# A two-layer graph attention kernel: swapping one PSUM copy and half of a softmax stage in ScalarE's order

**Profile.** How to read it: one execution, slowest core, us unless ns; L and a number is a source line. 1 busy time by engine, 2 the same in 40 slices (tenths; PEclk the granted TensorE clock), 3 DMA queues, 4 the chain that set the end, 5 groups by cost and what they waited for, 6 DMA issues and landing times. The chain is left out here.

```text
span 2322.3 us, 39366 instructions
## 1 busy us (share of the span) xinstructions
PE 2261.0 (97%) x13268; PEld 1875.6 (81%) x13268; DVE 1943.0 (84%) x5507; ACT 1213.1 (52%) x3474; POOL 980.6 (42%) x1146
## 2 busy tenths in 40 slices
PE   8999999999999999999999999999999999999986
PEld 5888888888888888888888888888888888888865
DVE  5579888889888889888888888898888898888886
ACT  5445555555555555546555546455555455555542
POOL 0153445443444543444543444533444533454423
PEclk9999999999999999999999999999999999999997
DMA  7333333333343333333333333333333333333321
GB/s 237 101 105 128 114 128 119 127 114 124 110 132 123 127 109 119 114 136 124 119 114 123 114 123 130 117 122 112 125 122 128 110 124 114 127 118 128 105 81 43
DMA packets 187305, 277.98 MB, mean 120 GB/s; under 512 B 24672, under 2 KB 122592, under 8 KB 182880
## 3 DMA queue, kind: packets, MB, share of 16 engines
q1 hardware_dynamic: 187104, 275.47, 35.7%
HBM read 166.54 MB, written 108.86 MB: 119 GB/s over the span
## 5 line engine op out<-in xcount | busy, mean ns | idle before, releaser
L1257 POOL TENSOR_TENSOR probs<-probs,rcp 128x512 f32<-128x512 f32 x256 | 290.7, 1152 | 932.4 <-DVE rcp L972 932.3
L737 ACT ACTIVATE probs<-probs,nmax 128x128 f32<-128x128 f32 x1024 | 397.3, 390 | 189.0 <-DVE nmax L962 188.7
L1032 DVE STREAM_TRANSPOSE x1n<-x1T 32x512 f32<-32x512 f32 x512 | 359.5, 702 | 7.6
L1265 POOL TENSOR_TENSOR x_lo<-xT_land,x_hi 128x512 fp32r<-128x512 f32 x124 | 169.1, 1395 | 339.7 <-ACT x_hi L691 339.7
L946 DVE SCALAR_TENSOR_TENSOR bias<-c_rows,a_c,ln_adj 128x128 f32<-128x128 f32 x128 | 136.3, 1122 | 156.5 <-ACT ln_adj L714 146.5
L962 DVE CUSTOM_DVE_ANT_0 probs<-bank,bias 128x128 f32<-128x128 f32 x1024 | 227.0, 285 | 2.8
L764 ACT ACTIVATE att<-att,stats 128x128 f32<-128x128 f32 x128 | 50.0, 391 | 326.6 <-DVE stats L1072 326.6
L222 PE MATMUL bank<-x_hi,wm_hi 128*128 128x512 f32 x512 | 209.6, 409 | 11.0 <-DVE x_lo L994 10.9
L222 PE MATMUL bank<-x_hi,wk_hi 128*128 128x512 f32 x512 | 205.4, 401 | 7.8 <-DVE x_lo L905 7.8
L749 ACT ACTIVATE x1n<-x1n,lnst 128x512 f32<-128x512 f32 x128 | 104.5, 816 | 197.4 <-POOL lnst L1278 197.4
L222 PE MATMUL bank<-wv_hi,x_hi 128*128 128x512 f32 x512 | 204.4, 399 | 2.8 <-ACT k_sb L721 2.8
(11 more groups left out here) (129 smaller groups left out, 5528.5 us busy)
## 6 DMA issues: line engine op xcount, KB each, us to landing
turn_dram<-turned SPq DMA_DIRECT2D x128, 512.0 KB, 2.6
probsT<-turn_dram SPq DMA_DIRECT2D x512, 128.0 KB, 2.6
out<-x1n SPq DMA_DIRECT2D x128, 256.0 KB, 2.0
xn<-in_x SPq DMA_DIRECT2D x126, 256.0 KB, 3.4
xT_land<-in_xT SPq DMA_DIRECT2D x31, 1024.0 KB, 7.2
adj_sb<-in_adj SPq DMA_DIRECT2D x32, 256.0 KB, 3.1
c_rows<-c_dram SPq DMA_DIRECT2D x32, 256.0 KB, 3.1
at_dram<-scratch SPq DMA_DIRECT2D x31, 256.0 KB, 2.0
```

What stands on the lines that cost most here:

```text
L737: op = nc.scalar.activation(probs[:, k, :], probs[:, k, :], ACT.Exp, bias=nmax[:, k:k + 1], scale=-1.0, accum_out=sums[:, k:k + 1])
L1032: op = nc.vector.transpose(x1n[b * BLK:(b + 1) * BLK, :, :] .rearrange("p g (c a s) -> p a c g s", c=C, a=P // BLK)[:, a, :, :, :], x1T[a ...
L1257: nc.gpsimd.tensor_tensor(probs[:, half, :], probs[:, half, :], rcp[:, half].unsqueeze(2).to_broadcast([P, HALF, P]), ALU.mult)\
L1265: nc.gpsimd.tensor_tensor(x_lo[:, c, :], xT_land[(t + 1) % 2][:, c, :], x_hi[:, c, :].bitcast(f32), ALU.subtract).then_inc(s["pool_x"], 1)
```

**Timings so far.**

- median of 3 runs: 2324.09 us (2322.09 to 2326.76)
- profiled execution: time / span: 2324.09 us / 2322.3 us
- mean granted clock of TensorE, share of full speed: 0.99
- TensorE busy: 2261.0 us (97%)
- VectorE busy: 1943.0 us (84%)
- ScalarE busy: 1213.1 us (52%)
- GpSimd busy: 980.6 us (42%)

**Computes.**

```python
# layer 0
Q, K, V = x @ W_q + b_q, x @ W_k + b_k, x @ W_v + b_v          # 8 heads of 64
scores = einsum('bihd,bjhd->bhij', Q, K) / sqrt(64)
scores = scores + (a[:, :, None] + c[:, None, :] + b_g + log(adjacency + EPS))[:, None]
x = einsum('bhij,bjhd->bihd', softmax(scores), V) + x
# layer 1
q, k = x @ Wq + bq, x @ Wk + bk
scores = where(mask, -1e18, einsum('bod,bid->boi', q, k) / sqrt(512))
attn = where(mask, 0, softmax(scores))
y = x + einsum('boi,bie->boe', attn, x) @ Wc
out = (y - mean) * rsqrt(var + 1e-5) * gamma + beta
```

**Change tried.** In ScalarE's order, in each of the 31 steps that have both layers, the first half of the exponentials of chunk 1 is put ahead of the copy of the second g chunk. Nothing else differs; all other engines keep their order and all waits stay as they are.

```diff
@@ -868,8 +868,8 @@
                 exps(t, 0, 1)
                 v_out(t, 3)
                 g_out(u, 0, False)
+                exps(t, 1, 0)
                 g_out(u, 1, False)
-                exps(t, 1, 0)
                 exps(t, 1, 1)
                 g_out(u, 2, False)
                 g_out(u, 3, False)
```

**Outcome.** The kernel now needs 0.68% more time.

The changed kernel takes 2339.43 us (2337.80 to 2343.95, 4 runs) against 2324.23 us for the kernel before in the same runs: a ratio of 1.0068, 95% interval 1.0050 to 1.0086, that is 15 us longer (12 to 20 us). The profiled execution took 2337.67 us, with a span of 2335.9 us.

A forecast was written before the change was run, and what follows sets the result against it. TensorE, busy for 97% of the span, was taken to bound the kernel. A stop of about 1.3 us less a 0.7 us gap leaves 0.6 us; times 31 steps, 18 us: 2324 + 18 = 2342 us, range 2333 to 2350.

The forecast's parts named there:

- Nothing is won on the softmax side: ScalarE, chunk 1 exponentials: they can't start earlier, since ScalarE already idles 1.64 us until VectorE has the row maxima.
- The second g_sb copy comes late and stops TensorE for 1.3 to 1.4 us a step: Second pair product: copy ready at about 1029.6, TensorE's weight load today at 1028.21, so TensorE stands still 1.3 to 1.4 us.
- The softmax side isn't pushed by the second half of the exponentials being 0.6 us later: VectorE's chain to the layer 1 exponentials: reciprocals stay at 1033.94, while the later half moves from about 1030.5 to 1031.1.
- A later gap of about 0.7 us absorbs part: TensorE's wait for k_sb, 0.64 us before 1045.71: a 1.3 us delay uses up 0.7 us, about 0.6 us carries on.
- Nothing behind it on TensorE has slack: TensorE after the k_sb gap: the remaining delay of about 0.6 us passes whole into the next stage.
- 31 steps times 0.6 us is 18 us: Sum over the run: about 0.6 us lost in each of 31 steps, 18 us on top of 2324 us.
- The stage repeats about every 70.6 us: Stage where the change acts: period about 70.6 us, once for each of 31 groups with both layers in flight.
- my central figure: Forecast for all eight exponentials ahead of the second g_sb copy: 2385 us, range 2378 to 2392.

**Why the prediction was right.**

The change was predicted to cost 18 us, 2342 us, and cost 15 us (12 to 20), 2339.43 us. The cause of the loss is that the copy of the second g chunk from PSUM to g_sb, which feeds TensorE, was put behind exponentials that have to wait for VectorE. TensorE, busy for 97% of the time, stood still for 1.0 us in each of 29 steps until that copy was done (29.3 us in all), and of the 1.29 us by which it was then late, a wait of 0.6 us later in the step took in 0.70 us. The chain of reasoning held in its main steps, with points that were too simple.

- *Nothing is won on the softmax side.* Right. ScalarE waited for VectorE's row maxima before and waits for them now: 4.37 us of idling in place of 1.64, with the first exponential at the same place in the step, within 0.01 us.
- *The second g_sb copy comes late and stops TensorE for 1.3 to 1.4 us a step.* Right, and this is the main cause. The copy starts 3.9 us later, TensorE comes to the product of this copy 1.17 us late, and is 1.29 us late behind the products of layer 1, slightly under the 1.3 to 1.4 us. With one projection of 2.7 us moved ahead of that product in TensorE's order, and ScalarE's changed order untouched, the whole loss vanished (2323.85 us against 2323.84 us for the kernel before in the same session). The same move in the kernel before took 2322.47 us, so it has no gain of its own.
- *The softmax side isn't pushed by the second half of the exponentials being 0.6 us later.* Right: reciprocals and layer 1 exponentials lie where they lay in the step, within 0.02 us.
- *A later gap of about 0.7 us absorbs part.* Right in its size. In the mean step the delay is 1.29 us ahead of the k projection and 0.59 us at the first probability product, and the step is 0.60 us longer (70.73 against 70.13 us). With two exponentials ahead of the copy instead of four, the delay was 0.52 us, all of it was swallowed, and the kernel took 2324.60 us. With eight, each regular step grew by the whole addition, 1.58 us, and the kernel took 2396.31 us. A bend like this, 1 us (not to be told from nothing), then 15, then 72 for two, four and eight exponentials, is that of a slack which is used up once; about 13 of the 72 us are falls of TensorE's clock after the longer stop.
- *Nothing behind it on TensorE has slack.* This was too simple. It holds for a late TensorE: the 0.59 us that are left at the first probability product are still there at the end of the step. But I also took it, ahead of a later run, to mean that the gap itself was worth its 0.7 us a step. With the layer 1 exponentials moved behind the k_sb and q_sb copies in the kernel before, the wait for k_sb was gone, and the time fell by 2 us (0 to 4 us) and not by 20: an early TensorE waits for VectorE's low parts instead (the wait for x_lo rose from 10.9 to 16.4 us, a new one for att1T_lo stood at 6.8 us). The changed kernel with the same move took 2340.48 us, no less than without it, so there the gap had indeed been used up. So the gap showed how far TensorE runs ahead of the other engines' chain in each step. Such slack swallows a delay, but removing the place where it shows doesn't win it. The Trainium skill, "Perfetto Trace Analysis", section "Optimization Strategies", advises, when the matmul engine sits idle waiting for others, to optimize those engines that block the critical path. The trace agrees, and shows that a wait alone doesn't tell that path: TensorE sat idle 18.0 us for ScalarE's copy, and 2 us were won by having that copy early.
- *31 steps times 0.6 us is 18 us.* Right in the step, though the wait for g_sb stands in 29 steps and not in 31. From the start of the first step with both layers to that of the last there are 30 steps, 2102.8 us before and 2120.8 us after: 18.0 us more. The profiled spans differ by only 13.6 us because the execution of the kernel before reached its first g product 4.0 us later (108.6 against 104.6 us), ahead of anything that the change touches, and the part behind the last step is 0.3 us longer there. Such a stretch of 30 steps varies: in three other kernels that lost nothing (the changed one with the projection moved ahead, the kernel before with the same move, and the one with two exponentials ahead) it took 2105.4 to 2105.8 us, 15 us less than in the changed kernel. So 18 us and the 15 us of the times are not to be told apart.
- *The stage repeats about every 70.6 us.* A wrong reading, without weight in the sum: the mean step of the kernel before is 70.13 us, and 70.6 us is the length of most steps of the changed kernel.

What stays open: which chain of the other engines holds the step of the kernel before at about 70.0 us once the wait for k_sb is gone. TensorE's waits name VectorE's low parts. ScalarE's wait for the DMA that brings the turned layer 1 attention rose from 42.6 to 60.2 us at the same time, by about as much as TensorE's wait for k_sb fell, which points at that DMA and at the layer 1 softmax ahead of it; no run isolated it.

**What to carry to other kernels.**

On an engine that works in order, look at who the moved instruction waits for. A copy that feeds the bounding engine should not stand behind work whose input comes later, here row maxima that came 2.3 us after the copy could start. Such a delay is paid only beyond the slack that the bounding engine shows later in the same period, so compare the two numbers before summing over the steps. But don't read the same slack as a gain to be had: shrink one wait and the next chain may hold the period.

**What the runs showed that I had not expected.**

TensorE's clock reacted to the longer stop. With 2.51 us of idling ahead of the second pair product the granted clock fell to 0.53 (mean over 3.3 us, mostly the level of 1.2 GHz) in 8 of 29 steps, at 1.6 us each, and stayed full in the others, whose stops are as long. This was with all eight exponentials ahead of the second g_sb copy. With 1.03 us of idling in nearly every step, in the changed kernel, no such stretch was seen between 100 and 2250 us, where the granted clock is 1.00. The Trainium skill, "TensorE: Matmul & The Clock Gate", section "Part 1: The HAM clock gate", says that a monitor of the engine's recent activity switches it between 2.4 GHz and 1.2 GHz; the trace agrees, with matmuls of 512 columns every 0.23 us at the one level and every 0.43 us at the other. With eight exponentials ahead these stretches make some 13 us (8 x 1.6), and the time lay 11 us above my central figure. What decides in which steps the clock falls stays open.
